# TensorE, ScalarE and VectorE go from the binary FFN to the attention without the meeting of the five engines

**Profiler page.** How to read it: one execution, slowest core, us unless ns; L and a number is a source line. 1 busy time by engine, 2 the same in 40 slices (tenths; PEclk the granted TensorE clock), 3 DMA queues, 4 the chain that set the end, 5 groups by cost and what they waited for, 6 DMA issues and landing times. The chain is left out here.

```text
span 4794.3 us, 68000 instructions
## 1 busy us (share of the span) xinstructions
PE 4093.5 (85%) x24660; PEld 3387.6 (71%) x24660; DVE 3474.5 (72%) x4975; ACT 2582.0 (54%) x4869; POOL 2586.9 (54%) x1858
## 2 busy tenths in 40 slices
PE   8899999979899999978888866767888888888864
PEld 7788888858788888857777755656676666667653
DVE  5466666655566666627888889988888788888887
ACT  6544444437344444447677653256666666666665
POOL 3122222233122210026666656878899889998987
PEclk9999999989999999989999967889999999999996
DMA  2022222221122210024444431255655556556658
GB/s 85 30 88 72 87 81 78 88 86 40 51 88 72 87 58 20 22 70 144 153 135 140 137 107 63 77 174 165 182 179 176 177 176 186 177 170 184 193 163 316
DMA packets 271490, 572.90 MB, mean 119 GB/s; under 512 B 37169, under 2 KB 157746, under 8 KB 271154
## 3 DMA queue, kind: packets, MB, share of 16 engines
q1 hardware_dynamic: 246578, 534.98, 33.4%
q0 software_dynamic: 24576, 33.57, 3.9%
HBM read 445.64 MB, written 122.81 MB: 119 GB/s over the span
## 5 line engine op out<-in xcount | busy, mean ns | idle before, releaser
L1536 POOL TENSOR_TENSOR scan_drive_sb<-scan_b_wide_sb,scan_du_sb 128x1024 f32<-128x1024 f32 x512 | 1301.1, 2562 | 317.5 <-DVE scan_h_sb L1448 310.6
L1448 DVE TENSOR_TENSOR_SCAN scan_h_sb<-decay_bank,scan_state_sb,scan_drive_sb 128x512 f32<-128x512 f32 x896 | 1116.7, 1268 | 99.7 <-ACT decay_bank L1786 96.2
L1786 ACT ACTIVATE decay_bank<-scan_delta_sb,a_neg_sb 128x512 f32<-128x512 f32 x1024 | 700.7, 687 | 375.0 <-DVE scan_h_sb L1448 370.5
L958 PE MATMUL ybank<-v_low_hi_lo_sb,pt_hi_b_sb 128*128 128x384 f32 x2048 | 663.5, 358 | 22.0 <-DVE pt_lo_b_sb L838 14.4
L1455 DVE TENSOR_TENSOR scan_ch_sb<-c_pair,scan_h_sb 128x1024 f32<-128x1024 f32 x512 | 614.3, 1200 | 69.6 <-PE c_pair L1623 68.1
L1634 PE MATMUL y_bank<-identity_sb,scan_ch_sb 128*128 128x128 f32 x4096 | 655.0, 293 | 5.0 <-ACT scan_temp_sb L1804 4.9
L838 DVE TENSOR_TENSOR pt_lo_b_sb<-pt,pt_hi_b_sb 128x512 fp32r<-128x512 f32 x512 | 353.0, 690 | 413.7 <-ACT pt_hi_b_sb L1001 413.7
L1634 PEld LDWEIGHTS y_bank<-identity_sb,scan_ch_sb 128*128 128x128 f32 x4096 | 549.9, 153 | 111.4 <-issue 15.2
L1623 PE MATMUL c_pair<-scan_cc_sb,select_state_sb 128*128 128x512 f32 x1024 | 386.2, 461 | 258.9 <-DVE scan_ch_sb L1455 257.9
L992 ACT ACTIVATE p_b_sb<-scores,softmax_cols_b_sb 128x1024 f32<-128x1024 f32 x256 | 285.8, 1116 | 552.0 <-DVE softmax_cols_b_sb L832 413.3
L959 PE MATMUL ybank<-v_low_hi_lo_sb,pt_lo_b_sb 128*128 128x256 f32 x2048 | 572.3, 279 | 0.0
(11 more groups left out here) (325 smaller groups left out, 9912.0 us busy)
## 6 DMA issues: line engine op xcount, KB each, us to landing
scan_b_wide_sb<-b_scratch SPq DMA_DIRECT2D x512, 512.0 KB
w_hi_scratch<-split_hi_sb SPq DMA_DIRECT2D x51, 512.0 KB, 2.8
w_lo_scratch<-split_lo_sb SPq DMA_DIRECT2D x51, 512.0 KB, 4.1
expert_hi_sb<-w_hi_scratch SPq DMA_DIRECT2D x48, 512.0 KB
expert_lo_sb<-w_lo_scratch SPq DMA_DIRECT2D x48, 512.0 KB
x_b_sb<-x SPq DMA_DIRECT2D x16, 512.0 KB, 4.0
g_scratch<-g_out_b_sb SPq DMA_DIRECT2D x16, 512.0 KB, 3.0
split_raw_sb<-WgT SPq DMA_DIRECT2D x16, 512.0 KB, 5.5
```

The source lines that it names most:

```text
L958: e.matmul(k.y_bank[:, 0:D + P], k.pt_hi[n % 2][:, cols], kv.v[:, block, :], start=(kb == 0), stop=False, skip_group_check=True)
L1448: e.tensor_tensor_scan(k.h[i % H_BUFFERS][:, j, :], k.decay_banks[S % DECAY_BANKS][:, :], k.drive[i % DRIVE_BUFFERS][:, j, :], start, ALU. ...
L1536: e.tensor_tensor(k.drive[i % DRIVE_BUFFERS][:, :, :], k.b_wide[i % B_BUFFERS][:, :, :], k.du[c % 2][:, :].unsqueeze(1).broadcast_to([P, P ...
L1786: e.activation(k.decay_banks[S % DECAY_BANKS][:, :], k.delta[c % 2][:, :], ACT.Exp, scale=wt.a[:, n:n + 1]).then_inc(k.s_decay, 1)
```

**Starting point.**

| what | before |
|---|---|
| time, median of 3 runs | 4803.73 us (4799.2 to 4808.76) |
| the profiled execution's own time | 4796.07 us |
| its span | 4794.3 us |
| TensorE matmuls busy | 4093.5 us, 85% |
| VectorE busy | 3474.5 us, 72% |
| ScalarE busy | 2582.0 us, 54% |
| GpSimd busy | 2586.9 us, 54% |

**Reference program.**

```python
# x: 2 x 4096 x 256, float32
xn = _layernorm(x)
s = _L0_attn_ref(xn, qkv, out_w, out_b)      # softmax(q k^T / 16) v, then out_w; low bands of qkv in fp16
g = _silu(_L0_ffn_ref(xn, w1, b1, w2, b2))   # gelu(x sign(w1) alpha1 + b1) sign(w2) alpha2 + b2
x = x + s * g
xn = _layernorm(x)
s = _L1_attn_ref(xn, ...)                    # selective scan, 64 states
g = _silu(_L1_ffn_ref(xn, ...))              # 16 experts and a shared one
x = x + s * g
```

**Modification.**

`Fence.pass_by` adds to the meeting's semaphore and doesn't wait. TensorE, ScalarE and VectorE use it between FFN and attention; GpSimd and SyncE still wait for all five. ScalarE gates the last two groups of a sequence in the first `residual` call of the attention, SyncE stores them in the third and waits for the landing in the seventeenth. The three engines wait instead for the single FFN semaphores that their first attention tiles need. PSUM banks are given in another order (`misc` first), and the FFN's input ring, two of its four output buffers and its norm columns move up in SBUF (`late_room`), away from what the attention writes first. The diff, cut where it only moves code or hands on arguments:

```diff
@@ -135,6 +135,10 @@
 
     def __init__(self, nc, sems):
         self.sem = sems.enter_context(nc.semaphore("stage_end"))
+
+    def pass_by(self, e):
+
+        e.drain().then_inc(self.sem, 1)
 
     def compute(self, e, w, stage):
         e.drain().then_inc(self.sem, 1)
...
@@ -408,6 +412,14 @@
         self.s_bias = self.sem("bias")
         self.s_gate = self.sem("gate")
 
+    def late_room(self, nc, ctx, sems):
+
+        room = Stage(nc, ctx, sems, "ffn_late")
+        self.above = room.sb("below_x_b", [P, 192])
+        self.x = room.ring("x_b", X_BUFFERS, [P, GT, D])
+        self.g_out += room.ring("g_late_b", G_BUFFERS - 2, [P, GT, D])
+        self.ln = LayerNorm(nc, ctx, sems, "ln0")
+
     def out_bank(self, G, i):
         return self.out_banks[2 * (G % 2) + i]
 
...
@@ -431,6 +443,33 @@
             begin(n)
 
 
+def ffn0_save(e, w, k, G, g_dram):
+    w.wait_ge(k.s_gate, G + 1)
+    e.dma_start(g_dram[G * GROUP:(G + 1) * GROUP, :].rearrange("(j p) d -> p j d", p=P),
+                k.g_out[G % G_BUFFERS][:, :, :]).then_inc(k.s_g_saved[G % G_BUFFERS], 16)
+
+
+def ffn0_gate(e, w, k, G):
+    g_out = k.g_out[G % G_BUFFERS][:, :, :]
+    w.wait_ge(k.s_bias, G + 1)
+    e.activation(g_out, g_out, ACT.Silu).then_inc(k.s_gate, 1)
+
+
+def ffn0_save_last(e, w, k, b, g_dram):
+    for G in (GROUPS * (b + 1) - 2, GROUPS * (b + 1) - 1):
+        ffn0_save(e, w, k, G, g_dram)
+
+
+def ffn0_gate_last(e, w, k, b):
+    for G in (GROUPS * (b + 1) - 2, GROUPS * (b + 1) - 1):
+        ffn0_gate(e, w, k, G)
+
+
+def gates_due(G, s):
+
+    return s == GATES_AT and G % 2 and G % GROUPS != GROUPS - 1
+
+
 def ffn0_sync(e, w, k, wt, a, b, g_dram):
     x_dram = a["x"]
 
...
-        w.wait_ge(k.s_gate, G + 1)
-        e.dma_start(g_dram[G * GROUP:(G + 1) * GROUP, :].rearrange("(j p) d -> p j d", p=P),
-                    k.g_out[G % G_BUFFERS][:, :, :]).then_inc(k.s_g_saved[G % G_BUFFERS], 16)
-
     def after(G, s):
-        if s == GATES_AT and G % 2:
-            save(G - 1)
-            save(G)
+        if gates_due(G, s):
+            ffn0_save(e, w, k, G - 1, g_dram)
+            ffn0_save(e, w, k, G, g_dram)
 
     ffn0_order(b, nothing, nothing, load, after, lambda n: weights0_sync(e, w, wt, a, n))
 
 
 def ffn0_landings(k, b):
     n = (b + 1) * GROUPS
-    return [(sem, 16 * len(range(i, n, X_BUFFERS))) for i, sem in enumerate(k.s_x)] + [
-        (sem, 16 * n // G_BUFFERS) for sem in k.s_g_saved]
+    return [(sem, 16 * n // G_BUFFERS) for sem in k.s_g_saved]
+
+
+def ffn0_x_landings(k, b):
+    n = (b + 1) * GROUPS
+    return [(sem, 16 * len(range(i, n, X_BUFFERS))) for i, sem in enumerate(k.s_x)]
 
 
 def ffn0_vector(e, w, k, wt, kv, b):
...
@@ -655,10 +688,11 @@
 
     def __init__(self, nc, ctx, sems):
         super().__init__(nc, ctx, sems, "attn")
-        self.scores = [self.ps(f"scores{i}", [P, KEYS]) for i in range(2)]
-        self.pt = [self.ps(f"pt{i}", [P, BANK]) for i in range(2)]
+        self.misc = self.ps("misc", [P, BANK])
+        scores0, pt0 = self.ps("scores0", [P, KEYS]), self.ps("pt0", [P, BANK])
+        scores1, pt1 = self.ps("scores1", [P, KEYS]), self.ps("pt1", [P, BANK])
+        self.scores, self.pt = [scores0, scores1], [pt0, pt1]
         self.y_bank = self.ps("ybank", [P, BANK])
-        self.misc = self.ps("misc", [P, BANK])
         self.q_hi = self.ring("q_hi_b", 2, [P, DC, GROUP], F32R)
         self.q_lo = self.ring("q_lo_b", 2, [P, DC, GROUP], F32R)
         self.p = self.ring("p_b", 2, [P, KEYS])
...
     return None
 
 
-def attention_sync(e, w, k, b, a, g_dram, x1_dram, xn_dram, w_dram):
+
+GATE_TILE, SAVE_TILE, SAVED_TILE = 0, 2, 16
+
+
+def attention_sync(e, w, k, ffn, b, a, g_dram, x1_dram, xn_dram, w_dram):
     x_dram = a["x"]
 
     def split_load(r):
@@ -783,6 +821,11 @@
             split_save(t - 1)
         if t < WEIGHTS:
             split_load(t)
+        if t % TILES == SAVE_TILE:
+            ffn0_save_last(e, w, ffn, b, g_dram)
+        if t % TILES == SAVED_TILE:
+            for sem, value in ffn0_landings(ffn, b):
+                w.wait_ge(sem, value)
         rows = slice(t * P, (t + 1) * P)
         x, s_x, n = k.x[t % 2], k.s_x[t % 2], t // 2
         w.wait_ge(s_x, 32 * n)
@@ -811,7 +854,10 @@
         (sem, 32 * len(range(i, saved, 2))) for i, sem in enumerate(k.s_w_saved)]
 
 
-def attention_vector(e, w, k, wt, b):
+def attention_vector(e, w, k, ffn, wt, b):
+    for slot in range(2):
+        w.wait_ge(ffn.s_g_saved[slot], 16 * GROUPS * (b + 1) // G_BUFFERS)
+
     def queries(G, band):
         w.wait_ge(k.s_q_hi, DC * G + band + 1)
         w.wait_ge(k.s_scored, 8 * GT * (G - 1))
@@ -908,7 +954,12 @@
     attention_order(b, nothing, nothing, nothing, nothing, nothing, nothing, nothing, residual)
 
 
-def attention_tensor(e, w, k, wt, kv, consts, b):
+def attention_tensor(e, w, k, ffn, wt, kv, consts, b):
+    groups = GROUPS * (b + 1)
+    w.wait_ge(ffn.s_kv, KEEPS * groups)
+    w.wait_ge(ffn.s_xt_lo, 2 * groups)
+    w.wait_ge(wt.s_products, 4)
+
     def scores(i, half):
         t, c = divmod(i, KEY_CHUNKS)
         G = t // GT
@@ -918,6 +969,8 @@
         q_hi, q_lo = k.q_hi[G % 2], k.q_lo[G % 2]
         w.wait_ge(k.s_q_lo, DC * (G + 1))
         w.wait_ge(k.s_exp, i - 1)
+        if i % STEPS == 1:
+            w.wait_ge(ffn.s_alpha, 2 * groups)
         e.matmul(out, q_hi[:, 0, rows], kv.k16[:, keys], start=True, stop=False)
         e.matmul(out, q_lo[:, 0, rows], kv.k16[:, keys], start=False, stop=False)
         e.matmul(out, q_hi[:, 1, rows], kv.k_hi[:, keys], start=False, stop=False)
@@ -983,7 +1037,10 @@
     attention_order(b, scores, nothing, nothing, turn, values, nothing, queries, residual)
 
 
-def attention_scalar(e, w, k, b):
+def attention_scalar(e, w, k, ffn, b):
+    for slot in range(2):
+        w.wait_ge(ffn.s_g_saved[slot], 16 * GROUPS * (b + 1) // G_BUFFERS)
+
     def exponentials(i):
         t, c = divmod(i, KEY_CHUNKS)
         v = k.cols[t % 2]
@@ -1006,6 +1063,8 @@
         e.activation(k.q_hi[G % 2][:, band, :], k.misc[:, :], ACT.Copy).then_inc(k.s_q_hi, 1)
 
     def residual(t):
+        if t % TILES == GATE_TILE:
+            ffn0_gate_last(e, w, ffn, b)
         yield
         w.wait_ge(k.s_y_turned, t + 1)
         w.wait_ge(k.s_out, t)
@@ -2780,6 +2839,8 @@
             with ExitStack() as half:
                 ffn = Ffn0(nc, half, ctx)
                 w0.raw_room(Stage(nc, half, ctx, "w0_raw"), ffn)
+                ffn.late_room(nc, half, ctx)
+                w0.late_raw(ffn)
             with ExitStack() as half:
                 attn = Attention(nc, half, ctx)
         with ExitStack() as stage:
@@ -2797,8 +2858,8 @@
             w, pace = Waits(e), Pace()
             for b in range(BATCH):
                 ffn0_tensor(e, w, ffn, w0, kv, consts, b)
-                fence.compute(e, w, 1 + 2 * b)
-                attention_tensor(e, w, attn, w0, kv, consts, b)
+                fence.pass_by(e)
+                attention_tensor(e, w, attn, ffn, w0, kv, consts, b)
                 fence.compute(e, w, 2 + 2 * b)
             layer1_steps(scan_tensor(e, w, scan, fills, w1, consts), moe_tensor(e, w, moe, fills, consts, pace), pace)
 
...
@@ -2835,8 +2896,8 @@
             w, pace = Waits(e), Pace()
             for b in range(BATCH):
                 ffn0_sync(e, w, ffn, w0, a, b, g_dram)
-                fence.queue(e, w, 1 + 2 * b, ffn0_landings(ffn, b) + weights0_landings(w0))
-                attention_sync(e, w, attn, b, a, g_dram, x1_dram, xn_dram, w_dram)
+                fence.queue(e, w, 1 + 2 * b, ffn0_x_landings(ffn, b) + weights0_landings(w0))
+                attention_sync(e, w, attn, ffn, b, a, g_dram, x1_dram, xn_dram, w_dram)
                 fence.queue(e, w, 2 + 2 * b, attention_landings(attn, b))
             last = combine_sync(e, w, combine, scan, moe, x1_dram, s_dram, acc_dram, out_dram)
             experts = moe_sync(e, w, moe, fills, a, pace, xn_dram, acc_dram, list_dram, w_dram, last)
```

More of the change, by code:

```diff
@@ L267, in raw_room, with late_raw @@
         self.raw_w1 = ffn.g_out[0:2]
+    def late_raw(self, ffn):
         flat = ffn.g_out[2][:, :, :].rearrange("p a b -> p (a b)")
@@ L385, in __init__ @@
         self.turn_bank, self.hid_banks, self.out_banks = self.banks[0], self.banks[1:4], self.banks[4:8]
-        self.x = self.ring("x_b", X_BUFFERS, [P, GT, D])
         self.xt_hi = self.ring("xt_hi_b", 2, [P, GROUP], F32R)
@@ L390, in __init__ @@
         self.x_16 = self.sb("x_16_b", [P, GT, P], F16)
-        self.g_out = self.ring("g_out_b", G_BUFFERS, [P, GT, D])
+        self.g_out = self.ring("g_out_b", 2, [P, GT, D])
         self.h_hi = self.ring("h_hi_b", SLOTS, [P, GROUP], F32R)
         self.h_lo = self.ring("h_lo_b", SLOTS, [P, GROUP], F32R)
-        self.ln = LayerNorm(nc, ctx, sems, "ln0")
         self.s_x = self.sem_ring("x_landed", X_BUFFERS)
@@ L441, in load @@
```

(24 more changed lines are left out.)

**Outcome.** The kernel needs nearly the same time, 0.31% less.

The changed kernel takes 4789.16 us (median of 8 runs, 4778.76 to 4792.12) against 4803.55 us (median of 8, 4798.33 to 4808.76) for the kernel before on the same chip. The ratio is 0.9969, with a 95% interval of 0.996 to 0.9978: 10.6 to 19.2 us less. The profiled execution of the changed kernel took 4791.81 us with a span of 4790.1 us (before 4794.3).

What follows compares the result with a forecast made beforehand. Neither engine work nor bandwidth was taken to bound the kernel around the change, but the last group's way to DRAM; 8.2 + 1.7 - 2.6 = 7.3 us per passage, 14.6 us for two, gave 4789 us, range 4775 to 4802.

Steps and rivals of the forecast that it cites:

- TensorE's wait: Between FFN and attention: TensorE begins queries at 173.49 instead of 181.70 us, a gain of 8.2 us per passage.
- TensorE's clock: Query and score matmuls after the passage: the high clock gives up to 3.4 us, half booked, 1.7 us per passage.
- The two gates among the first tiles: ScalarE in the attention's first tiles: 3.4 us of work against a 0.8 us pause, a loss of 2.6 us per passage.
- The delay that they bring to ScalarE's next copy: Between one step's exponential and ScalarE's next copy: a 1.28 us table load and two 1.06 us passes, 3.4 us.
- the sum: Per passage from FFN to attention: 8.2 + 1.7 - 2.6 = 7.3 us gained; 14.6 us for two passages.
- way to a slower kernel: Gates stop TensorE 3.4 + 1.3 us, clock low 11 us: 10 us lost per passage, about 4807 us; slower: 0.04.
- the table load back to the exponential: ScalarE behind the late gates: this load should fit mostly into the pause before the exponential; no loss booked.

Runs made afterwards that it cites:

- four variants: Changed kernel with the meeting kept, 4796.69 us; with gates of two elements, 4786.02 us; with gates as plain copies, 4786.94 us; with gates ahead of the attention, 4790.72 us.
- Two placements of the same tail: Gates among the attention's first tiles (changed kernel), 4789.16 us; against it, gates moved ahead of the attention, before ScalarE's first query copy, 4790.72 us.

**Why the prediction was right, and which terms were off.**

The prediction gave 4789 us, in a range of 4775 to 4802; measured were 4789.16 us, 14.4 us less than before. The main cause is the one it named: TensorE stood still for 8.2 and 7.9 us between binary FFN and attention, because the meeting opened only when the last group's bias, gate and store to DRAM were done, and the change lets it pass. After the change these waits are 0 and 0.3 us. With the meeting put back in TensorE, ScalarE and VectorE, and all the rest of the change kept, TensorE waits 3.87 us in each passage, layer 1 starts at 2062.8 us as before (2063.1), and the time is 0.9988 of before, where the whole change has 0.9969. The change made the two ways from FFN to first exponential 18.6 us shorter. That run keeps 8.9 of them, since the meeting no longer waits for gate and store (8.4 us are the shorter waits); the other 9.7 us come from the passing alone. In both kernels the two gates, which ScalarE now does among the attention's first tiles, take 7.5 us back.

Point by point:

- TensorE's wait, predicted as 8.2 us gained in each of two passages: 8.2 and 7.6 measured. Right.
- TensorE's clock, predicted to give 1.7 us more a passage, half of a possible 3.4 that would need the high level through ten query and seven score matmuls; no reason was given for the half. From FFN to first exponential a passage became 9.7 and 9.0 us shorter, of which the wait is 8.2 and 7.6, so 1.4 and 1.3 us are the clock's. All ten query matmuls did run at 2.4 GHz, which made the way to the first score matmul in the first passage 2.1 us shorter beside the wait; then the clock fell for 6.8 us and the scores ran at 1.2 GHz, so that the way from there to the first exponential became 0.7 us longer. It fell although TensorE had not waited longer than 1.6 us at once since the FFN's last sums. The Trainium skill, TensorE: Matmul & The Clock Gate, section Why this matters for your kernels, warns that idle gaps of TensorE between bursts of matmuls bring its clock back to the half rate. The trace agrees for the 8.2 us wait before the change, 2.2 us into which the granted clock fell to 0.50; the fall at 178.0 us, behind shorter gaps, goes beyond it, and the measurement decides.
- The two gates among the first tiles, predicted as a loss of 2.6 us a passage: this term was sized too small. They cost 3.8 us (47.44 against 43.69 us from first to eighth exponential). The delay that they bring to ScalarE's next copy was judged well: TensorE waited 2.44 us. The step that failed is that the sum added nothing for the clock here, though the way to a slower kernel named it: behind this wait it is at 1.2 GHz for 3.4 us, which costs about 1.5 us by subtraction. With plain copies of the same size in place of the gates, so with no table change, TensorE waited 1.02 us, the clock stayed up and the loss was 0.8 us; with copies of two elements it was nil. That the table load back to the exponential fits into ScalarE's pause was right: 0.89 us of the pause was left behind it.
- The sum, predicted as 7.3 us a passage, became 5.9 and 5.2 in the traces, together 11.1 instead of 14.6 us. The runs gained 10.6 to 19.2 us, which holds both. That the median fell on the predicted value is therefore partly luck.
- The strongest way to a slower kernel, a stop of 4.7 us at the gates with a low clock for 11 us, did not occur: the stop was 2.44 us and the low clock lasted 3.4 us.

The Trainium skill, ScalarE: Activation LUTs, section What ACT_TABLE_LOAD costs, gives about 1283 ns for a table load and 1380 ns for a drain, 2.66 us for each switch. The trace agrees with 1.28 us for the load. It shows no drain beside it at this place, and the measurement decides: the load ahead of the late gates starts at 217.97 us, where the instruction before it ends (217.96), and the Silu starts at 219.27 us, 1.30 us later.

What stays open: the times of the experiments do not follow the traces to the microsecond. With the meeting kept the trace has 1.4 us less than before and the runs 1 to 10 us less; with gates of two elements the trace has 8.3 us less than the changed kernel (7.6 of them the gates') and the medians 3 us. A kernel's runs spread over 12 us and more, and in the profiled pair layer 1 alone took 5.6 us longer after the change (4790.1 - 2053.3 against 4794.3 - 2063.1 us), which no part of the change explains. So the two profiled spans differ by 4.2 us only; the gain of the whole kernel rests on the medians of eight runs, the cause on the durations at the two passages. Between the passages the changed kernel and its four variants run the same instructions, and their traces differ too: from the eighth exponential to the end of the second FFN they took 962.9 to 967.0 us. Why the clock falls at one short wait and not at another also stays open.

**What to carry to other kernels.**

A meeting of all engines between two stages is priced by the last engine's last act; if the tail behind the last shared result is a bias, a gate and a store, let the engines that don't need them go on with waits on single semaphores, and place buffers so that the early writes hit nothing alive. Work moved into the next stage is not free because its engine is half busy: count the pause at the place where it lands against its length, and add a table load ahead of a foreign activation function and one behind it, each against its own pause (here the first delayed TensorE and the second did not). Then ask whether the wait that is left lowers TensorE's clock. Two placements of the same tail can be worth the same (11.1 and 10.6 us here); compare them before the more intricate one is kept.

**What the runs showed of the hardware that was not expected.**

- In the changed kernel TensorE's clock fell to 1.2 GHz at 178.0 us with no pause over 1.6 us ahead of it; from 173.4 us until then TensorE was busy for 2.84 of 4.6 us. So a fall needs no single long pause ahead of it. It also fell at the end of a single wait of 2.44 us (granted clock 0.50 from 222.4 to 225.8 us), while with one of 1.02 us in otherwise dense work it did not (1.00 from 218 to 226 us).
- With the two table loads of 1.28 us out of the late gates, 2.95 us came back, more than their own 2.56, although only the first had delayed anything: TensorE's wait became 1.42 us shorter, and its clock stayed up.
